# One block for the whole program, and the four own images' norms started inside the recurrence

### Which function is being tuned?

```python
# h: (32, 1025, 64), float32
z = layernorm(h)                                  # (x - m) / sqrt(v + 1e-5)
for t in range(32):                               # recurrence over images
    s = tanh(z[t] @ W_ih.T + b_ih + b_hh + s @ W_hh.T); hidden[t] = s
h = h + hidden
x = layernorm(h)
# attention with a mixture of experts behind it
g = x * rsqrt(mean(x * x) + 1e-6) * ln1_w         # rmsnorm
q, k, v = g @ wq.T, g @ wk.T, g @ wv.T            # 4, 2, 2 heads of 16
q = q * cos + rotate_half(q) * sin;  k = k * cos + rotate_half(k) * sin
x1 = x + causal_attention(q, k, v) @ wo.T
h = h + x1 + experts(rmsnorm(x1, ln2_w))
```

### Which lines change?

There is one block for the whole program, and no semaphore is cleared. The recurrence's copies of hidden states on ScalarE are gone: DMAs move the swapped halves, and GpSimd adds them to the stream. TensorE centres each own hidden state inside the recurrence, and VectorE adds that to the image already centred. One variance serves both norms, as the RMS norm of a layer-normed row can be had from the first variance: two Ln and two Exp read the same PSUM tile. The projections' weights are 64x64 blocks in place of 128x128 with zeros. The q, k and v weights and the rotary tables are loaded during the recurrence, into the buffer that the MLP has left; all other constants and the expert weights are loaded, and GpSimd's memsets begin, when the fourth image is normed. SyncE's order behind that is unchanged (`store(0)`, `load(0)`, `store(1)`, ...). VectorE splits image 0, GpSimd the other three; ScalarE places v instead of VectorE.

The core of the diff, with lines that only changed their indentation left out:

```diff
-    def clear(self):
-        used, self.used = self.used, []
-        with self.nc.Block() as block:
-            @block.sync
-            def _(sp):
-                for s in used[0::4]:
-                    sp.sem_clear(s)
...
 # front_phase, SyncE, behind the selected rows
+            sp.wait_ge(mlp_ready, B)
+            for x in ("wqkv", "ln1", "cos", "sin"):
+                sp.dma_start(own_s[x], A[x]).then_inc(own_s["in"], 16)
+            for r in range(BO):
+                for q in range(2):
+                    sp.wait_ge(tanh_done[q], FIRST + r + 1)
+                for h in range(2):
+                    sp.dma_start(own_hidden[r][rows(h)], hidden[FIRST + r][rows(1 - h)]).then_inc(hidden_in, 16)
...
 # front_phase, TensorE
+            def centre_hidden(r):
+                if r == 0:
+                    pe.wait_ge(normed[2], B)
+                else:
+                    pe.wait_ge(own_s["squared"], 2 * r - 1)
+                for q in range(2):
+                    for h in range(2):
+                        last = nc.tensor.matmul(S[2][rows(h), q, 0:CH], centre[rows(1 - h), rows(1 - h)],
+                                                hidden[FIRST + r][rows(1 - h), q, :], start=True, stop=True)
+                last.then_inc(own_s["centred"], 1)
...
+                if i > FIRST:
+                    centre_hidden(i - FIRST - 1)
+            centre_hidden(BO - 1)
+            for r in range(2):
+                own_variance(nc, pe, r, S[3], own_squares[r], cst, own_s)
...
 # front_phase, ScalarE
-                    if i >= FIRST:
-                        ...
-                        for h in range(2):
-                            nc.scalar.activation(hid[i % 2][rows(h), :, :], hidden[i % 2][rows(1 - h), :, :], ACT.Copy)\
-                                .then_inc(hid_done, 1)
+            act.preload_act_table_set("natural_log_exp_and_others")
...
 # front_phase, GpSimd
+            for r in range(BO):
+                pool.wait_ge(hidden_in, 32 * BO)
+                nc.gpsimd.tensor_tensor(R[:, r, :, :], R[:, r, :, :], own_hidden[r], op=ALU.add).then_inc(own_s["h_added"], 1)
...
 # front_phase, VectorE
-                    if i >= FIRST + 2:
-                        add_hidden(i - 2 - FIRST)
+            for r in range(BO):
+                dve.wait_ge(own_s["centred"], r + 1)
+                nc.vector.tensor_tensor(HN[:, r], HN[:, r], S[2][:, :, 0:CH], ALU.add).then_inc(own_s["squared"], 1)
+                dve.wait_ge(own_s["squared"], 2 * r + 1)
+                nc.vector.tensor_tensor(own_squares[r], HN[:, r], HN[:, r], ALU.mult).then_inc(own_s["squared"], 1)
...
 # back_phase, SyncE: now behind these two waits, then 6 loads of masks and constants,
 # 5 loads of expert weights, store(0), load(0), store(1), store(2), load(1), store(3), tops(0, q) as before
+            sp.wait_ge(h_normed, BO)
+            sp.wait_ge(own["h_added"], BO)
...
 # back_phase, the block of norms on TensorE, ScalarE and VectorE is gone
-                        mm2(nc, cen[s % 2], cst["centre"], H3[:, s]).then_inc(centred, 1)
-                        mm2(nc, var[i % 2], cst["average"], sq4[i % 2]).then_inc(var4_ready, 1)
-                        mm2(nc, var[i % 2], cst["average"], sq5[i % 2]).then_inc(var5_ready, 1)
...
 # back_phase, GpSimd: memsets behind these two waits
+            pool.wait_ge(own["h_added"], BO)
+            pool.wait_ge(h_normed, BO)
...
 # back_phase, TensorE
+            def plain_product(i):
+                pe.wait_ge(h_normed, i + 1)
+                ...
+                for q in range(2):
+                    for m in range(2):
+                        for h in range(2):
+                            k = slice(64 * h, 64 * h + 64)
+                            last = nc.tensor.matmul(plain[h][64 * m:64 * m + 64, q, 0:CH], wq[k, 0, 64 * m:64 * m + 64],
+                                                    HN[k, i, q, :], start=True, stop=True)
+            for i in range(BO):
+                plain_product(i)
+                for h in range(2):
+                    turned_product(i, h)
+                    if h == 0 and i + 2 < BO:
+                        own_variance(nc, pe, i + 2, pair[3], own["squares"][i + 2], cst, own)
+                if i >= 1:
+                    turn_v(i - 1)
+            turn_v(BO - 1)
...
 # back_phase, ScalarE
+            def roots(r):
+                act.wait_ge(own["var_ready"], r + 1)
+                if r >= 2:
+                    act.wait_ge(h_normed, r - 1)
+                nc.scalar.activation(XO[:, r], pair[3][:, :, 0:CH], ACT.Ln, bias=1e-5)
+                nc.scalar.activation(root5[r % 2], pair[3][:, :, 0:CH], ACT.Ln, bias=1e-11, scale=1.0 + 1e-6).then_inc(own["rooted"], 1)
+                act.wait_ge(own["rooted"], 2 * r + 1)
+                nc.scalar.activation(XO[:, r], XO[:, r], ACT.Exp, scale=-0.5)
+                nc.scalar.activation(root5[r % 2], root5[r % 2], ACT.Exp, scale=-0.5).then_inc(own["rooted"], 1)
+            roots(0)
+            roots(1)
+            copy_v(0)
+            roots(2)
+            first_part(0)
+            second_part(0)
+            roots(3)
+            for i in range(1, BO):
+                copy_v(i)
+                first_part(i)
+                place_v(i - 1)
+                second_part(i)
+            place_v(BO - 1)
...
 # back_phase, VectorE
+            def norm(r):
+                dve.wait_ge(own["rooted"], 2 * r + 2)
+                nc.vector.tensor_tensor(XO[:, r], HN[:, r], XO[:, r], ALU.mult)
+                nc.vector.tensor_tensor(HN[:, r], HN[:, r], root5[r % 2], ALU.mult).then_inc(h_normed, 1)
+            norm(0)
+            rope(0)
+            norm(1)
+            dve.wait_ge(p1_done, 1)
+            nc.vector.tensor_tensor(qs[0][:], qc[0][:], part[0][:, 0, :], ALU.subtract).then_inc(d1_done, 1)
+            norm(2)
+            dve.wait_ge(p2_done, 1)
+            nc.vector.tensor_tensor(part[0][:, 2, :], qs[0][:], part[0][:, 1, :], ALU.subtract).then_inc(p3_done, 1)
+            rope(1)
+            norm(3)
+            rope(2)
+            rope(3)
```

More of the change, by code:

```diff
@@ L1 @@
+import itertools
 import numpy as np
@@ L32 @@
 NH, NKV, HD = 4, 2, 16
+NQK = (NH + NKV) * HD
 TB, NTB = 114, 9
@@ L118 @@
 CUT_STEP = 4
+W_AT = 20
 LEAD = 3
@@ L401, in top_total @@
             ins.then_inc(counted, 1)
[L403 to L423, removed]
-                for q in range(2):
[L425 to L430, removed]
-                    for h in range(2):
[L432 to L486, removed]
-                            pe.wait_ge(silu_done, r)
-                        mm2(nc, S[0], wg[:], XN[:, r, :, :]).then_inc(g_ready, 1)
-                        if r < LAG - AHEAD:
-                            x = B - LAG + AHEAD + r
-                            spread_it(pe, x, 0, x)
@@ new lines, in _, with first_products, later_products @@
+        @block.tensor
+        def _(pe):
+            def first_products():
+                pe.wait_ge(in1, 16 * len(first))
+                nc.tensor.matmul(S[2][0:2 * PD, 0, 0:128], wtokT[:], centre, start=True, stop=True).then_inc(products, 1)
+                pe.wait_ge(pos_ready, 1)
+                mm2(nc, S[3], centre, pos).then_inc(products, 1)
+            def later_products():
+                pe.wait_ge(in2, 16 * len(second))
+                nc.tensor.matmul(S[2][:, 0, 0:128], woT[:], centre, start=True, stop=True)
+                for m in range(2):
+                    nc.tensor.matmul(S[2][:, 0, 128 + D * m:128 + D * m + D], w2T[:, 128 * m:128 * m + 128],
+                                     centre[0:D, 0:D], start=True, stop=True)
+                nc.tensor.matmul(S[2][:, 1, 0:1], centre, ab[:], start=True, stop=True)
+                nc.tensor.matmul(S[2][:, 1, 1:2], centre, b2[:], start=True, stop=True).then_inc(products, 1)
+            pe.wait_ge(wtok_in, 16)
+            for r in range(B):
+                if r == 2:
+                    first_products()
+                if r % 2 == 0:
+                    pe.wait_ge(patch_in[r // 2 % NPATCH], 16 * (r // 2 // NPATCH) + 16)
+                if r >= 2:
+                    pe.wait_ge(placed, r - 1)
+                mm2(nc, S[r % 2], (wtok if own(r) else wtokc)[:], patch[r // 2 % NPATCH][:, r % 2, :, :])\
+                    .then_inc(emb_ready, 1)
+                if r == 2:
+                    pe.wait_ge(copies, 2)
+                if 2 <= r < 2 + BO:
+                    centre_own(pe, r - 2, 0)
+                if r == 6:
+                    later_products()
+                if r % 4 == 3 and r >= 7:
+                    sums(pe, (r - 7) // 4, 0)
+                if r >= LAG:
+                    if r == LAG:
+                        pe.wait_ge(copies, 7)
+                    spread_it(pe, r - LAG, 0, r - LAG)
+            sums(pe, B // TILES_ - 1, 0)
+            for r in range(B - LAG, B - LAG + AHEAD):
+                spread_it(pe, r, 0, r)
+            pe.wait_ge(placed, B)
```

(177 more changed lines are left out.)

1944 lines of the change are left out of this document (875 added, 1069 removed).

### What did one profiled run look like?

The page is one execution under the profiler, slowest core; times in us unless marked ns, Lnnn a source line. Parts: engine busy times, 40 slices in busy tenths (PEclk is TensorE's granted clock), DMA queues, the critical chain, the costliest instruction groups (busy, mean ns, idle before and its releaser), DMA issues. The chain is left out here.

```text
span 831.9 us, 18925 instructions; the slowest of 8 cores (820.5 to 831.9 us)
## 1 busy us (share of the span) xinstructions
PE 735.5 (88%) x7838; PEld 420.8 (51%) x7838; DVE 519.4 (62%) x967; ACT 394.7 (47%) x659; POOL 193.8 (23%) x161
## 2 busy tenths in 40 slices
PE   6988998799999998699677598999889789899997
PEld 4656775335655554265354444544444335455554
DVE  2575654763542585454357778878873658766765
ACT  2444224307777765577544144455446644233342
POOL 0001434692000396200416511111213210000000
PEclk9998999899999987688677589999998969999999
DMA  7620000000001675000325804040000000000000
GB/s 195 154 79 1 1 1 0 2 1 2 2 2 18 138 160 103 1 3 2 86 97 88 141 3 59 1 59 1 2 1 2 1 1 3 2 15 14 2 16 14
DMA packets 18581, 30.66 MB, mean 37 GB/s; under 512 B 5726, under 2 KB 7776, under 8 KB 18368
## 3 DMA queue, kind: packets, MB, share of 16 engines
q1 hardware_dynamic: 17920, 28.40, 16.4%
q10 hardware_dynamic: 576, 1.05, 0.3%
HBM read 25.82 MB, written 3.55 MB: 35 GB/s over the span
## 5 line engine op out<-in xcount | busy, mean ns | idle before, releaser
L1690 DVE TENSOR_REDUCE mx<-pair 114x1 f32<-114x456 f32 (+3 forms) x188 | 108.1, 607 | 24.7 <-PE pair L1532 12.2
L697 ACT ACTIVATE gelu_out<-front_ps,b 128x514 f32<-128x514 f32 x128 | 84.8, 689 | 73.7 <-PE front_ps L531 73.0
L1671 ACT ACTIVATE prob<-pair 128x684 f32<-128x684 f32 (+5 forms) x144 | 82.1, 596 | 78.2 <-PE pair L1581 55.9
L1966 ACT ACTIVATE sq<-pair 128x514 f32<-128x514 f32 x88 | 52.8, 600 | 95.5 <-PE pair L1869 90.7
L1529 PE MATMUL pair<-k_stack,q_stack 96*114 96x456 bf16 (+3 forms) x240 | 75.5, 352 | 12.7 <-DVE mx L1690 7.0
L2016 DVE TENSOR_TENSOR ex_hu<-sq,pair 128x514 f32<-128x514 f32 x88 | 60.8, 691 | 39.4 <-PE pair L1869 36.9
L531 PE MATMUL front_ps<-XN,w 64*64 64x257 f32 x1024 | 80.2, 396 | 0.5 <-ACT gelu_out L697 0.5
L1869 PE MATMUL pair<-HN,ex_w 64*64 64x257 f32 x896 | 72.1, 396 | 2.6 <-DVE we L1224 1.7
L547 PE MATMUL front_ps<-gelu_out,w2c 64*64 64x257 f32 x896 | 69.6, 403 | 2.5 <-DVE XN L893 2.1
L1578 PE MATMUL pair<-q_stack,k_stack 98*128 98x342 bf16 (+8 forms) x288 | 60.3, 281 | 5.6 <-ACT prob L1671 3.1
L363 DVE TENSOR_TENSOR XN<-HC,front_ps 128x514 f32<-128x514 f32 x64 | 43.3, 688 | 27.1 <-PE front_ps L101 27.1
(11 more groups left out here) (244 smaller groups left out, 1417.5 us busy)
## 6 DMA issues: line engine op xcount, KB each, us to landing
gelu_out<-in_patches SPq DMA_DIRECT2D x16, 393.5 KB
XO<-sel_rows SPq DMA_DIRECT2D x40, 128.5 KB, 5.2
silu_sel_hid<-sel_rows SPq DMA_DIRECT2D x24, 128.5 KB, 5.3
q_stack<-parts_d SPq DMA_DIRECT2D x24, 128.5 KB, 4.6
parts_d<-part SPq DMA_DIRECT2D x12, 192.8 KB, 7.2
k_stack<-parts_d SPq DMA_DIRECT2D x24, 64.2 KB, 4.9
ex_w<-in_ex_w SPq DMA_DIRECT2D x2, 704.0 KB, 7.9
out<-ex_out ACTq DMA_DIRECT2D x4, 257.0 KB, 2.8
```

What stands on the lines that cost most here:

```text
L697: nc.scalar.activation(gelu_out[:, x % 2, m, q, :, :], S[(4 * x + k) % 2][:, :, 0:CH], ACT.Gelu_apprx_tanh, bias=b1[:, m:m + 1]).then_inc( ...
L1671: nc.scalar.activation(prob[(u // 2) % 3][0:m, 2 * kv:2 * kv + 2, 0:w], ps[n % 2][0:m, :, 0:w], ACT.Exp, scale=0.25).then_inc(expd, 1)
L1690: nc.vector.tensor_reduce(out, places[(NU * x + n) % len(places)][0:TB, 0:nh * w].rearrange("p (h n) -> p h n", h=nh), axis=AX.X, op=ALU.m ...
L1966: nc.scalar.activation(sl[n % 2][:], place("g", n)[:, :, 0:CH], ACT.Silu).then_inc(silu_done, 1)
```

### How long did it take before?

| what | value |
|---|---|
| time, 3 runs | 834.97, 839.77 (median), 879.82 us |
| profiled execution: time, span of the slowest core (core 7) | 833.69 us, 831.9 us |
| spans of the 8 cores | 820.5 to 831.9 us |
| mean granted TensorE clock, cores | 0.912 to 0.946 |
| busy: TensorE, VectorE, ScalarE, GpSimd | 735.5 (88%), 519.4 (62%), 394.7 (47%), 193.8 (23%) us |
| TensorE busy, core 7, 400 to 420 and 420 to 440 us | 12.98 and 15.80 us of 20 |
| TensorE busy, core 7, 450 to 460 and 470 to 480 us | 3.38 and 4.68 us of 10 |
| TensorE busy, core 7, 500 to 520 us | 18.57 us of 20 |

### What was predicted before the run?

No engine was taken to bound the changed stretch, but a dependent chain from last tanh to first scores. The split's 26 us gain became 7 to 12 after delays; 9 taken from 836 gave 827 us, 814 to 838 at 8 in 10.

### What happened to the run time?

New time over old: 1.011, so slower.

The changed kernel is slower: 847.59 us median against 837.4 us, and 1.011 times the kernel before, 95% interval [1.0059, 1.0161].

What follows compares the result with a forecast made beforehand.

Steps and rivals of the forecast that it cites:

- the count from the last tanh to the fourth norm: From the last tanh: centring and variance 2, four roots 2.5, norm 1.5, product 1.3, rotation 5; fourth norm near 424.
- product 1.3, rotation 5: Projection of image 0 after its norm: 1.3 us for the product, 5 us for the rotation, ahead of its split.
- The part given back: Behind the fourth norm: 11 loads delay `store(0)`, landing near 441; scores near 453, maxima near 463; 26 us become 7 to 12.
- The gains ahead of it: Last recurrence steps save 2 us in all; from the last tanh on, the split of image 0 ends near 418, 26 us earlier.
- the 53.2 of the count: Start of attention: first scores were counted to begin near 453 instead of 459.89.
- The rival: Weights' transfer holds up store, stack loads and second store by 20 us more: 846 us; no chance of its own given.

### Why was the prediction wrong?

**The main cause.** The change was forecast at 827 us and 9 us faster; it was 847.59 us and 1.1% slower. Two things that the change brings ate its gain: the rotated projection (the product of q and k that is multiplied by the sine, 96 columns) in blocks of changing shape, and loads and memsets made to wait for the fourth norm. With the projection's second block widened from 32 to 64 columns, so that all blocks have one shape, the ratio to the kernel before fell from 1.011 to 0.996. With the expert loads and memsets moved out of the way of the first store and split instead, it fell to 0.995 (intervals up to 1.0001 for either alone, so the loss is gone but no gain is shown); with both, to 0.986 [0.9744, 0.998]. In the profiled executions the time from the last tanh to the end was 442.7 us, 10.7 less with the first, 11.1 less with the second and 21.7 less with both; before the change it was 429.9. The first is the one that the forecast missed. The reverse test agrees: the mixed shapes put alone into the kernel before cost it 2.8%.

**The step that failed** is the count from the last tanh to the fourth norm, "product 1.3, rotation 5", "the fourth norm, near 424 by my count", which is 24 us after a last tanh at 399.8. It ended 35.9 us after the last tanh (median of the cores). The rotation of image 0 alone ran from 412.04 to 422.82, 10.8 us instead of 5, because each of the two rotated products in it (one for each half image) took about 4.1 us. The 5 us are what the kernel before takes for this rotation (4.7 us, from 431.79 to 436.50 on its core 7), so the count let the new blocks cost nothing. The diff has 96 columns cut into 64 and 32: the block shape changes after every two passes, and the two column blocks never run side by side. In one shape they do, and the same number of passes takes 1.94 us, at the same granted clock of 0.50. Most of the difference is this lost overlap: passes start 0.43 us apart within a shape and 0.56 across a change, so the three changes within a product add 0.4 us, and some 1.7 of the 2.15 us come from passes that run one behind the other. Four of these products stand ahead of the fourth norm; the single shape brought that norm forward by 9.7 us, to 26.2. The other 2.1 us of the delay stand ahead of the first product. The Trainium skill says it on its page TensorEngine Tiling (Array Packing), section Tiling Modes, Key Properties: a change of the tiling mode, not of the tile alone, drains TensorE, while different tiles can load weights and multiply in parallel. The trace agrees with both halves: with changes the passes never overlap across blocks (4.09 us), without them the two blocks' passes start within 0.01 us of each other (1.94 us).

**What the clock had to do with it.** With the mixed shapes put alone into the kernel before, that kernel took 1.028 times its time. The six cores granted 0.50 to 0.74 in 430 to 450 us ended the projections 66 to 76 us after the last tanh, the two at 1.00 at 56, and untouched it is 50. So the low clock raises what the shape costs: on a core at 1.00 the eight passes of a rotated product took 2.31 us, in the changed kernel at 0.50 they took 4.09. It isn't the cause by itself: with one shape they took 1.94 us at 0.50. With full blocks padded by zeros the clock was higher (0.66 against 0.50 in 420 to 440 us), and the fourth norm came no sooner (28.2 us after the last tanh against 26.2).

**The part given back** was named, and its stages came out as counted. I expected the first store to stand behind eleven loads, among them the expert weights, and first scores 29 us behind the fourth norm (424 to 453); measured were 29.6 (35.9 to 65.5). From the fourth norm to the maxima I had 39 us; it was 39.4. What I didn't name is that GpSimd's memsets hold up the split of image 1 and with it ScalarE, which waited 13.48 us on one core, the slowest; the repair moved memsets and loads together, so their shares weren't told apart.

**The gains ahead of it** came about, up to the first rotated product. From the start of the last tanh but three to the end of the last it took 6.1 us instead of 7.9 on the slowest core of each kernel, 1.8 us less where 2 were expected (5.5 instead of 7.8 in the median of the cores). The first product with the projections' weights began 8.1 us after the last tanh, where I had 6. The split of image 0, forecast for 18 us after the last tanh, was done at 25.3 and, with one block shape, at 19.8: the same mis-sized product stands in it twice.

**One term put right does not make the forecast right.** With one block shape the ratio was 0.996, some 3 us of the 9, and the first scores began 54.6 us after the last tanh, near the 53.2 of the count. A part of what is left lies in the kernel before, whose times were read from its slowest core: there the first scores began 58.1 us after the last tanh and the maxima 69.2, but in the median of the cores 55.8 and 66.0. Against that median, scores at 53.2 gain 2.6 us and not 4.9. What the other part is was not told apart.

**The rival was misplaced.** The strongest way to the slower side was given as the weights' transfer holding up stores and loads by 20 us more than counted, at 846 us. The time came out so, but not by that way: the part behind the fourth norm was on time. A changing tile shape was no rival at all, and it should have been, since the shape stands in the diff, and the trace of the kernel before has no block of 64 rows and 32 columns from which its cost could be taken.

**Taking the loads late has its own trap.** Moved behind all maxima, the expert weights made the kernel 1.033 times as long: on one core GpSimd waited 44.6 us to scale them, and TensorE 22.6 us for the softmax denominators behind that in GpSimd's queue.

### What carries over to other kernels?

Cut a small matrix product into blocks of one shape, even if some columns are computed for nothing: here 128 columns in one shape took less than half the time of 96 in two, since blocks of one shape ran side by side. Read the counts of the kernel before from several cores, and not from the slowest alone. When a barrier is taken away, look at what used to be hidden in the stage behind it; transfers and memsets that waited beside other work may now stand on the chain, and an in-order queue needs each piece both late enough for the chain ahead and early enough for the engine that uses it. When a chain has a term repeated several times, check that term's form first, since an error in it is multiplied.

### What did the runs show of the hardware?

- A change of block shape between 64x64 and 64x32 costs the overlap of the two blocks, and a short stop (0.13 us a change at a granted clock of 0.50): eight passes take 4.09 us at a granted clock of 0.50 and 2.31 us at 1.00 with mixed shapes, 1.94 us at the low clock in one shape.
- TensorE can show as busy for 20.00 of 20.00 us and be granted only 0.50, as on core 1 of the kernel before with mixed shapes. Its passes were 48 in that stretch, where core 0, at 1.00, had 86. So the busy share does not tell the clock. Why two cores of eight were at the upper level was not tested.
- In the recurrence some cores were granted 0.81 throughout (both kernels' slowest, in 360 to 380 us), which is neither of the two levels. Others had 1.00 there, with the last tanh 8 to 14 us earlier in the changed kernel. Core 2 of it:

```profile
360.00:380.00 20.00, 20.00 (x305) 12.50 (x301) 12.37 (x20) 14.70 (x30) 0.00 (x0) 0.81 0.01 2
```

The Trainium skill, on its page TensorE: Matmul & The Clock Gate, section Part 1: The HAM clock gate, Seeing it yourself, names a peak-current limit that takes a whole die to 13/16 of the clock, 81.2%. The value agrees with these rows, but in the changed kernel cores 2 and 3 had 0.81 and cores 0 and 1 of the same die 1.00 in that stretch, so the runs here bear out the level and not that a whole die takes it together.
